# All phi evaluations on VectorE, and the rank comparison at the head of a period

## The diff under test

All phis are on VectorE, in the one instruction that it had for its own groups. In each period the first phi stands where it stood, and the other three (before: one) follow `score(n-1)`. `rank_tile(n-2)` moves from behind the phis to the head of the period, between `x_shift` and the statistics of the output projection. GpSimd loses its `phi`, and the two semaphores of it go.

```diff
-def phi_by_gpsimd(key):
-    return key[1] >= 2 and key[2] % 2 == 1
...
         def wait_phi(e, key):
-            e.wait_ge(s_phg if phi_by_gpsimd(key) else s_phi, PHI_N[key])
+            e.wait_ge(s_phi, PHI[key] + 1)
...
-            def phi(key):                       # GpSimd
-                blk, g = key[1], key[2]
-                p = PHI[key]
-                wait_evicted(e, key)
...
-                e.tensor_scalar(er.c(a, 512), er.c(a, 512), 1.0, None, ALU.min
-                                ).then_inc(s_pmin, 1)
-                e.wait_ge(s_pmin, PHI_N[key])
-                e.tensor_tensor(
-                    qk.ap(qk_at(blk, g >= 8, 0, g % 8), (1024, 4), (1, 128)),
-                    er.ap(a, (128, 4), (1, 128)), er.ap(a + 512, (128, 4), (1, 128)),
-                    ALU.add).then_inc(s_phg, 1)
...
             for n in range(NT):                 # GpSimd
-                mine = [k_ for k_ in period_groups(n) if k_ in PHI and phi_by_gpsimd(k_)]
                 if n >= 1:
                     x1_bias(n - 1)
-                for key in mine[:1]:
-                    phi(key)
                 if n >= 2:
                     default_row(n - 2)
                     split_gain(n - 2)
-                for key in mine[1:]:
-                    phi(key)
...
             for n in range(NT):                 # VectorE
-                groups = [k_ for k_ in period_groups(n)
-                          if k_ in PHI and not phi_by_gpsimd(k_)]
+                groups = [k_ for k_ in period_groups(n) if k_ in PHI]
                 mask_A(n, 0)
                 if n + 8 < 36:
                     x_shift(n + 8)
+                if n >= 2:
+                    rank_tile(n - 2)
                 if n >= 1:
                     ao_stats(n - 1, 0)
                 mask_A(n, 1)
...
                 for key in groups[1:]:
                     phi(key)
-                if n >= 2:
-                    rank_tile(n - 2)
```

More of the change, by code:

```diff
@@ L338, in build_program @@
         s_g, s_eva, s_evv, s_phi = sem("s_g"), sem("s_eva"), sem("s_evv"), sem("s_phi")
-        s_phg, s_pmin = sem("s_phg"), sem("s_pmin")
         s_kT = [sem("s_kT0"), sem("s_kT1")]
@@ L432, in turn_k @@
                 blk = n // 4
-                wait_phi(e, ("qk", blk, 6))
                 wait_phi(e, ("qk", blk, 7))
@@ L559, in split_gain @@
                                        ALU.subtract))
-            def phi(key):
-                blk, g = key[1], key[2]
-                p = PHI[key]
-                wait_evicted(e, key)
[L566 to L570, removed]
-                e.tensor_scalar(er.c(a, 512), er.c(a, 512), 1.0, None, ALU.min
-                                ).then_inc(s_pmin, 1)
-                e.wait_ge(s_pmin, PHI_N[key])
-                e.tensor_tensor(
-                    qk.ap(qk_at(blk, g >= 8, 0, g % 8), (1024, 4), (1, 128)),
-                    er.ap(a, (128, 4), (1, 128)), er.ap(a + 512, (128, 4), (1, 128)),
-                    ALU.add).then_inc(s_phg, 1)
             def gather(buf, slot, k, done):
@@ L632, in gpsimd_program @@
                                     ).then_inc(s_wv[hf], 16)
-                    wait_phi(e, ("qk", 7, 14))
+                    wait_phi(e, ("qk", 7, 15))
                     e.memset(v1s[0].ap(64, (65, 64), (1, 1)), 1.0).then_inc(s_vones, 1)
@@ L1557, in scores_A @@
                 if r == 0:
-                    wait_phi(e, ("qk", blk, 14))
                     wait_phi(e, ("qk", blk, 15))
```

## What the kernel has to compute

```python
def _phi(x):
    return jax.nn.elu(x) + 1.0            # min(exp(x), 1) + relu(x)
...
q, k, v = (_phi(qkv[0]), _phi(qkv[1]), qkv[2])
...
S = S + k_t[..., :, None] * v_t[..., None, :]; z = z + k_t
num = jnp.einsum('bhde,bhd->bhe', S, q_t)
den = jnp.maximum(jnp.sum(z * q_t, axis=-1, keepdims=True), EPS)
...
x = x + _layernorm(attention(_layernorm(x)))
scores = _layernorm(x) @ w_router
_, idx = jax.lax.top_k(scores, 512)       # per sequence
...                                       # softmax attention and SwiGLU on the chosen rows
out = x.at[rows, idx].set(x_proc)
```

## Baseline

| What | Value |
|---|---|
| median of three runs | 1309.22 us |
| profiled execution, its own time | 1311.31 us |
| its span on the slowest core (core 6) | 1309.8 us |
| PE busy | 1036.1 us (79%) |
| DVE busy | 729.2 us (56%) |
| ACT busy | 576.1 us (44%) |
| POOL busy | 356.5 us (27%) |
| chain that ended last | PE 61%, DVE 14%, issue 9%, DMA 6%, ACT 5%, POOL 2% |

### One profiled run, no edit

The page is one execution under the profiler, slowest core; times in us unless marked ns, Lnnn a source line. Parts: engine busy times, 40 slices in busy tenths (PEclk is TensorE's granted clock), DMA queues, the critical chain, the costliest instruction groups (busy, mean ns, idle before and its releaser), DMA issues.

```text
span 1309.8 us, 22556 instructions; the slowest of 8 cores (1294.1 to 1309.8 us)
## 1 busy us (share of the span) xinstructions
PE 1036.1 (79%) x6618; PEld 507.0 (39%) x6724; DVE 729.2 (56%) x1640; ACT 576.1 (44%) x1199; POOL 356.5 (27%) x597
## 2 busy tenths in 40 slices
PE   2798779798878788887799876658666869999994
PEld 1343444344434344443344333334233434444441
DVE  3444677677677677675567655574254551044353
ACT  2564454546454546453355232246256444333111
POOL 3000134635353446355346311211010002013000
PEclk9799788889888889887788788769787989999997
DMA  9942446444435364424344950657962235855011
GB/s 232 171 95 59 104 101 117 89 106 102 94 85 109 65 123 96 89 50 89 89 90 93 153 110 17 115 132 136 102 140 49 51 71 96 141 86 151 17 65 48
DMA packets 135208, 128.63 MB, mean 98 GB/s; under 512 B 106118, under 2 KB 106630, under 8 KB 134320
## 3 DMA queue, kind: packets, MB, share of 16 engines
q1 hardware_dynamic: 116688, 76.60, 28.5%
q0 software_dynamic: 17824, 50.33, 20.6%
q10 hardware_dynamic: 576, 0.24, 0.1%
HBM read 114.56 MB, written 20.97 MB: 103 GB/s over the span
## 4 chain that ended last, share of the span: by engine, by line
PE 61%; DVE 14%; issue 9%; DMA 6%; ACT 5%; POOL 2%; SPq 1%; DVEq 1%; ACTq 0%; POOLq 0%
PE pj L1492 18%; PE pOO L1582 11%; PE pj L1550 11%; PE pj L1500 6%; DMA arena<-arena 3%; PE pj L1803 2%; DVE arena L876 2%; PE pj L1534 2%; PE pXY L1567 2%; PE pOO L1803 1%; PE pXY L1803 1%; DVE arena L814 1%; SPq L481 1%; DMA arena<-out,arena 1%; DVE arena L849 1%
## 5 line engine op out<-in xcount | busy, mean ns | idle before, releaser
L1492 PE MATMUL pj<-arena 128*128 128x512 bf16 x1242 | 297.1, 395 | 8.0 <-issue 5.2
L1492 PEld LDWEIGHTS pj<-arena 128*128 128x128 bf16 x1280 | 125.3, 101 | 158.2 <-issue 42.1
L1582 PE MATMUL pOO<-arena 128*128 128x512 bf16 x482 | 152.0, 467 | 18.6 <-DVE arena L834 14.0
L1500 PE MATMUL pj<-arena 128*128 128x512 bf16 x630 | 161.4, 405 | 2.8 <-ACT arena L1244 1.4
L1550 PE MATMUL pj<-arena 128*128 128x512 bf16 (+1 forms) x687 | 158.4, 386 | 6.5 <-ACT arena L1263 2.1
L534 POOL TENSOR_TENSOR arena<-arena 128x1 f32<-128x1 f32 x32 | 6.1, 191 | 394.8 <-DVE arena L797 394.8
L1550 PEld LDWEIGHTS pj<-arena 128*128 128x128 bf16 (+1 forms) x704 | 68.0, 99 | 90.2 <-issue 14.7
L774 DVE TENSOR_TENSOR arena<-pXY,arena 128x512 bf16<-128x512 f32 x128 | 82.0, 682 | 28.1 <-PE pXY L1567 27.6
L1500 PEld LDWEIGHTS pj<-arena 128*128 128x128 bf16 x640 | 63.7, 103 | 78.8 <-issue 26.6
L1209 ACT ACTIVATE arena<-arena 128x1024 bf16<-128x1024 f32 (+1 forms) x40 | 49.6, 1239 | 96.2 <-DVE arena L745 96.2
L1221 ACT ACTIVATE arena<-pj 128x512 f32<-128x512 f32 x128 | 75.9, 593 | 35.8 <-PE pj L1492 25.9
(11 more groups left out here) (195 smaller groups left out, 1649.0 us busy)
## 6 DMA issues: line engine op xcount, KB each, us to landing
arena<-x_in SPq DMA_DIRECT2D x64, 512.0 KB, 5.3
out<-arena SPq DMA_DIRECT2D x32, 512.0 KB, 2.9
arena<-w POOLq DMA_DIRECT2D x23, 256.0 KB, 5.1
arena<-w POOLq DMA_DIRECT2D x10, 512.0 KB, 18.8
arena<-w POOLq DMA_DIRECT2D x5, 1024.0 KB, 22.1
arena<-aqk POOLq DMA_DIRECT2D x16, 256.0 KB, 12.5
arena<-fqk POOLq DMA_DIRECT2D x16, 256.0 KB, 7.6
arena<-av POOLq DMA_DIRECT2D x2, 1024.0 KB, 28.8
```

Of the source, the lines that this page charges most:

```text
L1492: r = e.matmul(dst[:, 0:512], wa.c(key[2] * 1024 + k * 128, 128), xlnT.c(base + k * 512, 512), start=(k == 0), stop=(k == 7))
L1500: r = e.matmul(dst[:, 0:512], xlnT.c(base + k * 512 + (key[1] % 4) * 128, 128), wa.c(16384 + key[2] * 4096 + k * 512, 512), start=(k == 0) ...
L1582: r = e.matmul((pO5, pO6)[hf][:, 0:512], oT.c(k * 128, 128), wo.c(k * 1024 + hf * 512, 512), start=(k == 0), stop=(k == 7))
```

## On the chip

Run time went down by 6.2%.

The changed kernel took 1224.65 us (median of four runs, 1224.13 to 1225.0) against 1308.81 us (median of four runs) of the kernel before on the same chip. The ratio is 0.9383, with a 95% interval of 0.9365 to 0.9401: 6.2% faster. In the profiled executions the 30 periods between the first `spread_scores` and the 31st took 578.2 us against 654.3 us (medians of the eight cores); all but some 7 us of the gain lies there (the stretch behind it went from 502.8 to 495.6 us).

The account below looks back on a forecast made before the run. TensorE sets the pace but waits at VectorE's tail, 46.8 us in 600 us of trace; about 1.0 us over 24 periods, 24 us, plus a few more, 27 us, gives 1282 us (1258 to 1306, 8 times in 10).

Parts of the forecast that it names:

- the comparison's wait lay on the path: TensorE at VectorE's tail: rank sums waited 35.0 us in 15 times for the comparison, all on the path.
- the head of the period has room for it: VectorE stood idle 2.51 us behind the output projection; most of the comparison fits there without delaying mask or statistics.
- the shift of VectorE's tail alone: Copied scores end earlier in VectorE's tail: 0.5 to 2 us per period, about 1.0 over 24 periods, hence 24 us.
- the predicted 24 us: Gain from the earlier VectorE tail, about 1.0 us in each of 24 periods; a few more elsewhere made 27 us.
- only 5.1 us that ScalarE's evictions had waited: ScalarE's evictions had waited 5.1 us for GpSimd's phis, which took 1.546 + 1.373 us each.
- two more phis per period on VectorE cost little: Two more phis of 0.69 us per period on VectorE, against 1.546 + 1.373 us each on GpSimd.
- ScalarE's turned output: The turned attention output on ScalarE moves back by about a microsecond, so not all of the wait comes back.
- the later evictions of the projection groups: The fourth group's eviction needs the late second phi's buffer (about 613.3), so the fourth phi ends at about 616.
- the case on the slower side: Late fourth eviction delays ScalarE's turned output and next output projection: 1.5 us in 24 periods net, about 1340 us; chance 0.08.

## Afterwards

### Why the prediction was wrong

The prediction was 1282 us, 1258 to 1306, where 1224.65 us was measured. The direction and the first place were right; the size was about a third of what came. The main cause of the measured outcome is that two stands of TensorE were taken away together, each with low-clock work behind it: the wait for the rank comparison at the end of every period, and the wait for GpSimd's last phi (an evaluation of the feature map on 512 columns) at the first scores of every block of four tiles. With the comparison moved alone the kernel took 1264.61 us against 1303.11 us of the kernel before beside it; with the last phi of each of six blocks moved as well, 1236.6 us; with all phis moved, 1224.65 us. Below, the loop is the 30 periods between the first `spread_scores` (TensorE's transposition of the router scores at the end of a period) and the 31st, where nearly all of the gain lies.

**That the comparison's wait lay on the path, and that the head of the period has room for it: right.** The wait of TensorE's rank sums for VectorE's comparison was 51.9 us in the loop on core 1 and is gone; the idle time of VectorE before the statistics of the output projection fell from 65.3 to 14.8 us over the whole span (slowest core of each). The room was not free: the attention result on TensorE waits 19.2 us for VectorE's residual addition, which now stands behind the comparison, where it had waited 9.0 us.

**That what comes back is the shift of VectorE's tail alone, 0.5 to 2 us and about 1.0 us per period over 24 periods, 27 us in all: the step that failed.** The loop shortened by 76.1 us in 30 periods, 2.5 us each. Three terms were missing from the sum; all three stood in it at nothing.

The first missing term is the clock. A gap of 2.76 us in the kernel before was followed by output projection matmuls at 1.2 GHz, 3.19 us for seven where eight take 1.89 us at 2.4 GHz. With the gap filled by 407 matmuls that nobody reads, and the comparison left where it was, the kernel took 1283.36 us against 1303.11 us. So about 20 us were paid behind the comparison's wait, beside the wait itself. Taken from the 38.5 us that moving the comparison alone gave, this leaves an estimate of about 19 us for the shift as such, net of other waits that grew and if the two add; the predicted 24 us for it are near that. The Trainium skill has such a case ("TensorE: Matmul & The Clock Gate", section "HAM oscillation — how this bites in real kernels"): gaps in each round of a loop send TensorE to the lower clock, and the work that follows starts slow every time. The traces here agree: in the loop the granted clock was the lower one for 136.5 us before, 58.0 us with the gaps filled and 39.3 us after the change.

The second missing term is the last phi of a block. The prediction counted for GpSimd's slowness only 5.1 us that ScalarE's evictions had waited. It left out that the first scores of a block wait for all phis of the block, 16.3 us in 6 waits in the loop on core 1 (7.5 us in 3 waits in the 600 us that the prediction was read from). GpSimd did the last of them last of all in its period, in two instructions. Once the comparison was out of the tail, TensorE came there earlier and the same wait grew to 28.5 us. Moving just these 6 of 48 phis was worth 28 us. Moving the other 42 without them was worth 16 us, but mostly at the same place: GpSimd came to its last phi earlier, and the wait shrank from 28.5 to 17.6 us.

The third missing term is a single period, the one in which the first rows chosen for the feed-forward block come in. GpSimd issued those transfers behind its phis, VectorE waited for them, and TensorE behind VectorE. With the comparison and the last phis moved this period still took 30.8 us; with all phis off GpSimd it took 22.5 us, and the transfers were issued 6.7 us earlier against the `spread_scores` that begins it. These 8.3 us are most of the last 12 us, from 1236.6 to 1224.65 us. They are read from the traces and were not tested by a run of their own.

**That two more phis per period on VectorE cost little: right, but only with the comparison moved.** With the phis moved and the comparison left in the tail the kernel was not faster (1321.15 and 1310.35 us against 1303.11 us): the wait for the comparison grew from 51.9 to 71.6 us, and these 19.7 us are more than the 16.3 us of waits on GpSimd that went away. The two parts of the change are not additive. Each takes away one of two waits, and each alone lets the other grow.

**That ScalarE's turned output (its copy of the transposed attention result, which the output projection reads) and the later evictions of the projection groups would take part of the gain back: right in kind.** After the change the output projection waits 12.1 us for the turned output, and the evictions wait 31.8 us for VectorE's phis, over the whole span (before, 7.1 us for GpSimd's and 1.8 us for VectorE's). On TensorE's path that is the 12.1 us, 0.5 us per period over 24 periods, far from the loss of 1.5 us per period net on which the case on the slower side was built. (That case was added up wrongly too: 24 times 1.5 us from 1309 us gives 1345 us, not about 1340.)

What stays open is the rest of those 12 us: about 1 us in the other periods of the loop and 3.1 us in the stretch behind it (498.7 to 495.6 us). Whether it comes from evictions that need not wait for GpSimd or from a VectorE that is slowed less was not tested.

### What to carry to other kernels

Count a stand of the engine that sets the pace twice: once for the wait and once for the work at the lower clock behind it; a run that fills the wait with useless matmuls measures the second part by itself. Before summing a change that takes one wait away, look for the next wait on the same path and ask whether it grows when the engine comes earlier, above all at places that only every fourth round has. Work that a whole block waits for should not stand last in the program order of a slower engine, even where that engine is mostly idle; here that held for six phis and for the transfers of one period.

### What the runs showed of the hardware

VectorE got faster when GpSimd lost its phis. The product of the router on VectorE, which reads two operands from SBUF (first row of each pair), and the residual, before and after (the 30 periods of the loop on core 1; count, busy us, mean ns):

```profile
L814 DVE SCALAR_TENSOR_TENSOR arena<-arena 128x1024 bf16<-128x1024 f32 x30 | 49.3, 1643 | 0.0
...
L801 DVE SCALAR_TENSOR_TENSOR arena<-pOO,arena 128x512 f32<-128x512 f32 x60 | 42.3, 747 | 0.3 <-issue 0.3
```

```profile
L775 DVE SCALAR_TENSOR_TENSOR arena<-arena 128x1024 bf16<-128x1024 f32 x31 | 37.8, 1219 | 0.0
...
L762 DVE SCALAR_TENSOR_TENSOR arena<-pOO,arena 128x512 f32<-128x512 f32 x60 | 42.3, 746 | 0.3 <-issue 0.3
```

The router's instruction fell from 1643 to 1219 ns, while the residual, which reads one operand from PSUM and one from SBUF, stayed at 747 and 746 ns. One period of the kernel before shows the two engines in each other's way (core 6):

```profile
361.77 1.26 POOL L574 TENSOR_TENSOR arena<-arena 128x512 bf16<-128x512 f32 x1
361.86 2.25 DVE L814 SCALAR_TENSOR_TENSOR arena<-arena 128x1024 bf16<-128x1024 f32 x1
363.01 1.16 POOL L517 TENSOR_SCALAR arena<-arena 128x1 f32<-128x1 f32 x1
```

GpSimd's addition ran from 361.77 to 363.03, and the router's product, begun 0.09 us after it, took 2.25 us: 1.17 us beside the rest of that addition and then 1.08 us, close to the 1.22 us that it takes when GpSimd has no phis. The next instruction of GpSimd, of one element per partition, took 1.16 us and ended with the router's product, where the median of its 32 executions is 0.19 us. The Trainium skill says the same ("SBUF — State Buffer", section "SBUF: two separate sides"): a VectorE instruction with two SBUF inputs and a GpSimd instruction that reads SBUF lock each other out for the whole instruction. The rows above show it in both directions. The 48 added phis of 0.69 us are 33 us of work, and VectorE's busy time still fell by 6.9 us over the span (slowest core of each); in the loop the router's product gave back 12.5 us of it (49.1 to 36.6 us, medians of the cores), and shorter instructions of VectorE got faster too (the one behind the router's product, on one element per partition, from 367 to 220 ns on core 1).
